# One turn of a fused attention pipeline, its stages put in a new order on every engine

## The edit

The order of the stages in a turn is rewritten on all engines. TQ is split: TC turns the context early in the turn, TX turns qn between UA and UB, each with two sequences to a bank. TT is split too: TA makes the first half of the keys in the turn of the group, and TB the second half at the start of the next turn. T1 and F0 come behind DX, MB and QK; UA, TX and UB come behind F0, ahead of VG, T2 and SC. GA and the scan and split of the decay sums are made at the end of the turn of group n, no more at the start of the next. The statistics of x3 move into the next turn. V now lives from VG(n) past the VG of two later turns, so there are three buffers for it, and the loop's body is unrolled over six turns instead of two. The load of x is issued ahead of the store of x3. In the diff the parts follow each other as sync, tensor, scalar, gpsimd, vector.

```diff
-STAGES = ("GA", "T1", "F0", "DX", "MB", "QK", "W0", "T2", "SC", "UA", "WT", "UB", "O",
-          "TQ", "WG", "VG", "WS", "WU", "TT", "WD")
-NEW, MID, OLD = {"TQ", "TT", "VG"}, {"GA", "DX", "MB", "QK", "UA", "UB"}, {"T1", "F0", "T2", "SC", "WT", "O"}
+STAGES = ("TB", "TC", "DX", "MB", "QK", "T1", "F0", "W0", "UA", "TX", "UB", "WG", "VG", "WS", "T2", "SC",
+          "GA", "WU", "TA", "WT", "O", "WD")
+NEW = {"TC", "TX", "VG", "GA", "TA"}
+MID = {"TB", "DX", "MB", "QK", "UA", "UB"}
+OLD = {"T1", "F0", "T2", "SC", "WT", "O"}
...
-        vg = [sb(f"vg{p}", [P, GB, VG]) for p in range(2)]
+        vg = [sb(f"vg{r}", [P, GB, VG]) for r in range(3)]
...
                     load(z + 3, 1 - p)
+                    load_x(z + 3, 1 - p)
                     store(z)
-                    load_x(z + 3, 1 - p)
...
-                        pe.wait_ge(key_ready, m + 1)
...
-                    if stage == "TQ":
...
-                    if stage == "TT":
...
+                    if stage == "TC":
+                        pe.wait_ge(c_in[p], 8 * (n - p) + 16)
+                        for i in range(GB // 2):
+                            o = open_("TC", i)
                             for c in range(EC):
+                                for k in range(2):
+                                    mm = pe.transpose(o[:, (2 * c + k) * P:(2 * c + k + 1) * P],
+                                                      cg[:, p, 2 * i + k, c * P:(c + 1) * P], ident[:, :])
+                            shut(mm, "TC", i)
+                    if stage == "TX":
+                        for i in range(GB // 2):
+                            o = open_("TX", i)
+                            pe.wait_ge(qn_ready, GB * n + 2 * i + 2)
...
+                    if stage in ("TA", "TB"):
+                        rows_at, turned = (0, qcT[p]) if stage == "TA" else (1, qcT[q])
...
-                            moved("TQ", b)
+                            moved("TC", b // 2)
+                            moved("TX", b // 2)
...
-                        pe.wait_ge(g_ready, 2 * m + 2)
+                        pe.wait_ge(g_ready, 2 * n + 2)
...
-                            shut(pe.matmul(o[:, 0:E], ewT[:, b, :], vg[p][:, b, 0:E],
+                            shut(pe.matmul(o[:, 0:E], ewT[:, b, :], vg[(r + 1) % 3][:, b, 0:E],
...
+                def half_copies(stage, first):
+                    for i in range(GB // 2):
+                        o, done = filled(stage, i)
+                        act.activation(qcT[p][:, first:first + EC, 2 * i:2 * i + 2, :],
+                                       o[:, :].rearrange("p (c b s) -> p c b s", c=EC, b=2), ACT.Copy).then_inc(done, 1)
...
+                    key_copy("TB", keyT[q][:, 1, :])
...
+                    half_copies("TC", EC)
...
+                        act.activation(D[:, b, :, :], o[:, :].rearrange("p (h s) -> p h s", h=NH),
...
+                    normalise(1, x1, z, nrm_ready[0])
+                    turned_copies("T1", x1T)
...
+                        act.activation(qn[:, b, :], xg[:, p, b, :], ACT.Identity, scale=rs[0][:, b:b + 1],
...
+                    products_out("UA")
+                if n is not None:
+                    half_copies("TX", 0)
+                if m is not None:
+                    products_out("UB")
+                if w is not None:
                     store_rows(w)
...
+                if y is not None:
+                    normalise_rows(y)
+                if n is not None:
+                    vg_copy(0)
+                if z is not None:
+                    normalise(2, x2, z, nrm_ready[1])
+                if n is not None:
+                    for b in range(1, GB):
+                        vg_copy(b)
+                if z is not None:
+                    turned_copies("T2", x2T)
...
+                    act.activation(gexp[:, :, :], gabs[:, :, :], ACT.Exp, scale=-1.0).then_inc(g_exp, 1)
...
+                if y is not None:
+                    scale_rows(y, (0, 1))
...
+                    o, done = filled("GA")
...
+                        o, done = filled("SC", b)
...
+                        o, done = filled("WT", b)
...
+                    key_copy("TA", keyT[p][:, 0, :])
...
+                if y is not None:
+                    scale_rows(y, (2, 3))
...
+                    cut(bank, 0)
+                    cut(bank, 1)
                 if n is not None:
                     power(0, n)
                     shifts(0, n)
...
+                if y is not None:
+                    power(3, y)
+                    shifts(3, y)
+                if m is not None:
+                    scale_heads(0)
+                    scale_heads(1)
+                if z is not None:
+                    power(2, z)
+                    shifts(2, z)
...
+                    statistics(0, xg[:, p, :, :], n)
+                if m is not None:
+                    cut_product(0)
+                    cut_product(1)
+                if y is not None:
+                    statistics(3, x3, y)
                 if z is not None:
                     for b in range(GB):
                         o, done = filled("F0", b)
...
                     statistics(2, x2, z)
...
+                if y is not None:
+                    row_steps(y)
...
+                    moved("VG", GB - 1)
+                    dve.tensor_tensor(gates[:, :, :], vg[r][:, :, E:E + 2 * NH],
...
+                    dve.tensor_tensor(heads, heads, hr[:, :].unsqueeze(2).broadcast_to([P, GB * NH, DH]),
...
+                    dve.tensor_tensor(nlf[:, :, 0:16].rearrange("p k (b h) -> p k b h", b=GB),
...
+                        dve.tensor_reduce(negmax[:, b:b + 1], ps[k][:, 0:P], AX.X, ALU.max,
...
+                    dve.tensor_tensor(x1[:, :, :], xg[:, q, :, :], hh[:, :, :], ALU.add).then_inc(x1_ready, 1)
+                if n is not None:
+                    moved("GA", 0)
+                    dve.tensor_tensor_scan(out=am[:, 1, :], data0=am[:, 0, :], data1=am[:, 0, :], initial=-3.0e38,
...
+                    dve.scalar_tensor_tensor(out=spl[p][:, :, :], in0=mid_b[:, :, :], scalar=below[0:96, 1:2],
...
+                    statistics(1, x1, m)
+                if z is not None:
+                    moved("SC", GB - 1)
+                    dve.reciprocal(einv[:, :], esum[:, :]).then_inc(inved, 1)
...
```

More of the change, by code:

```diff
@@ L297, in schedule @@
         def schedule(eng, turn):
-            turn(Banks(FIRST, 0, 0), 0, None, None, None, None, 0)
-            turn(Banks(SECOND, len(FIRST), 0), 1, 0, None, None, None, 1)
+            turn(Banks(FIRST, 0, 0), 0, None, None, None, None, 0, 0)
+            turn(Banks(SECOND, len(FIRST), 0), 1, 0, None, None, None, 1, 1)
             start = len(FIRST) + len(SECOND)
[L302 to L309, removed]
+            turn(Banks(BODY, start, 0), 2, 1, 0, None, None, 0, 2)
+            turn(Banks(BODY, start, ROUNDS), 3, 2, 1, 0, None, 1, 0)
+            with eng.Fori(0, (NG - 4) // 6) as j:
+                for k in range(6):
+                    z = 6 * j + k + 2
+                    turn(Banks(BODY, start, z * ROUNDS), z + 2, z + 1, z, z - 1, z - 2, k % 2, (k + 1) % 3)
+            turn(Banks(NEXT, start, (NG - 2) * ROUNDS), None, NG - 1, NG - 2, NG - 3, NG - 4, 0, NG % 3)
+            turn(Banks(LAST, start + len(NEXT), (NG - 2) * ROUNDS), None, None, NG - 1, NG - 2, NG - 3, 1, (NG + 1) % 3)
         def feed_forward(eng, turn, behind={}):
@@ L324, in feed_forward @@
                 static(g)
-        nothing = Banks([], 0, 0)
         @block.sync
@@ L439, in _, with turn @@
             mm.then_inc(wpe, 1)
-            def turn(bank, n, m, z, y, w, p):
+            def turn(bank, n, m, z, y, w, p, r):
                 q = 1 - p
@@ new lines, in turn @@
+                    if stage == "TX":
+                        for i in range(GB // 2):
+                            o = open_("TX", i)
+                            pe.wait_ge(qn_ready, GB * n + 2 * i + 2)
+                            for c in range(EC):
+                                for k in range(2):
+                                    mm = pe.transpose(o[:, (2 * c + k) * P:(2 * c + k + 1) * P],
+                                                      qn[:, 2 * i + k, c * P:(c + 1) * P], ident[:, :])
+                            shut(mm, "TX", i)
@@ new lines, in turn @@
+                    if stage in ("TA", "TB"):
+                        rows_at, turned = (0, qcT[p]) if stage == "TA" else (1, qcT[q])
+                        o = open_(stage)
+                        for c in range(EC):
+                            mm = pe.matmul(o[:, :], GT[:, c, rows_at * P:(rows_at + 1) * P],
+                                           turned[:, EC + c, :, :].rearrange("p b t -> p (b t)"),
+                                           start=(c == 0), stop=(c == EC - 1))
+                        shut(mm, stage)
@@ L666, in _, with scale_rows, normalise_rows, whole_rows @@
                            scale=1.0 / 16.0).then_inc(wcopy, 1)
```

(195 more changed lines are left out.)

232 lines of the change are left out of this document (42 added, 190 removed).

## What the kernel has to compute

```python
x = x + mlstm(layernorm(x), ctx, ctx)        # 4 heads; gates from q, k, v; causal decay matrix D
x = x + layernorm(x) @ (ternary(W0) * scale).T
q = layernorm(x) @ Wq; k, v = split(ctx @ Wkv)
x = x + softmax(q @ k.T / 16) @ v
h = layernorm(x)                             # int8-like rows, ternary weights
x = x + bitlinear(silu(bitlinear(h, Wg)) * bitlinear(h, Wu), Wd)

# in mlstm, per head
log_fg = log_sigmoid(fg); cs = cumsum(log_fg)
log_D = cs - shifted(cs).T + ig.T, causal;  D = exp(log_D - max(log_D))
C = (q @ k.T / 8) * D
h = C / max(|sum(C)|, exp(-max(log_D))) @ v;  h = head_layernorm(h) * (1 + out_w)
```

## Where the time went without the edit

| what | before |
|---|---|
| time, median of 3 runs (lowest to highest) | 816.94 us (810.99 to 819.92) |
| the profiled execution's own time | 810.74 us |
| its span | 808.9 us |
| mean granted TensorE clock | 0.972 of full speed |
| TensorE matmul busy | 713.7 us (88%) |
| VectorE busy | 610.2 us (75%) |
| ScalarE busy | 584.3 us (72%) |
| GpSimd busy | 425.2 us (53%) |
| chain that ended last, by engine | PE 43%, DVE 32%, ACT 12%, issue 7%, POOL 3% |

### Profiler output for the unedited kernel

How to read it: one execution, slowest core, us unless ns; L and a number is a source line. 1 busy time by engine, 2 the same in 40 slices (tenths; PEclk the granted TensorE clock), 3 DMA queues, 4 the chain that set the end, 5 groups by cost and what they waited for, 6 DMA issues and landing times.

```text
span 808.9 us, 16362 instructions
## 1 busy us (share of the span) xinstructions
PE 713.7 (88%) x4942; PEld 528.2 (65%) x4942; DVE 610.2 (75%) x1620; ACT 584.3 (72%) x1298; POOL 425.2 (53%) x629
## 2 busy tenths in 40 slices
PE   3877989989999899998998989984678899999996
PEld 2675776767768677676776776863435566666664
DVE  4584867877778778786787877875468799999995
ACT  2455677777877778777787787773656788888885
POOL 6653545545446364554655545544034566666665
PEclk9889999999999999999999999997799999999999
DMA  9101102121121211211202111100412233433421
GB/s 300 39 2 53 52 28 79 33 74 53 39 78 39 65 52 39 86 36 60 78 13 91 52 39 52 39 14 27 130 52 70 82 109 94 124 88 110 128 65 61
DMA packets 72622, 55.06 MB, mean 68 GB/s; under 512 B 20093, under 2 KB 72318, under 8 KB 72582
## 3 DMA queue, kind: packets, MB, share of 16 engines
q1 hardware_dynamic: 64134, 50.37, 19.7%
q10 hardware_dynamic: 8448, 4.20, 1.8%
HBM read 29.39 MB, written 20.97 MB: 62 GB/s over the span
## 4 chain that ended last, share of the span: by engine, by line
PE 43%; DVE 32%; ACT 12%; issue 7%; POOL 3%; DMA 1%; SPq 0%; DVEq 0%; ACTq 0%; POOLq 0%
PE bank L609 10%; DVE st L1018 8%; PE bank L574 8%; PE bank L559 7%; PE bank L626 5%; ACT nrm L702 4%; PE bank L582 4%; PE bank L567 4%; DVE C L1221 3%; DVE x L1163 3%; PE bank L618 3%; DVE hh L1176 2%; DVE x L1179 2%; DVE hmax L1224 2%; DVE mv L1021 2%
## 5 line engine op out<-in xcount | busy, mean ns | idle before, releaser
L609 PE MATMUL bank<-WGU,fqT 128*128 128x512 bf16 x512 | 126.1, 386 | 12.2 <-ACT D L808 5.1
L894 POOL TENSOR_TENSOR rs<-ve,minus_half 128x4 f32<-128x4 f32 x64 | 79.7, 1246 | 86.5 <-DVE ve L1024 85.1
L702 ACT ACTIVATE nrm<-x,shift,rs 128x256 f32<-128x256 f32 x128 | 66.5, 590 | 46.6 <-POOL shift L901 44.9
L567 PE MATMUL bank<-ident,nrm 128*128 128x128 f32 x256 | 55.0, 303 | 50.9 <-ACT nrm L702 44.0
L1221 DVE SCALAR_TENSOR_TENSOR C<-bank,fback,D 128x1024 f32<-128x1024 f32 x64 | 82.1, 1284 | 17.8 <-ACT D L808 12.6
L909 POOL TENSOR_SCALAR_AFFINE_SELECT D<-D 128x512 f32<-128x512 f32 x64 | 41.1, 666 | 100.1 <-ACT D L740 100.1
L609 PEld LDWEIGHTS bank<-WGU,fqT 128*128 128x128 bf16 x512 | 48.9, 99 | 65.8 <-DVE C L1221 15.8
L923 POOL TENSOR_TENSOR hh<-us,head_scale 128x256 f32<-128x256 f32 x64 | 44.0, 697 | 82.6 <-ACT usq L764 82.6
L808 ACT ACTIVATE D<-bank,fback 128x1024 f32<-128x1024 f32 x64 | 71.3, 1114 | 21.0 <-PE bank L609 20.2
L812 ACT ACTIVATE fhT<-bank 128x1024 f16<-128x1024 f16 x64 | 65.5, 1023 | 21.6 <-PE bank L618 20.8
L1224 DVE TENSOR_REDUCE hmax<-C 128x1 f32<-128x1024 f32 x64 | 78.1, 1220 | 2.2
(11 more groups left out here) (174 smaller groups left out, 1693.0 us busy)
## 6 DMA issues: line engine op xcount, KB each, us to landing
out_dram<-x SPq DMA_DIRECT2D x32, 512.0 KB, 3.0
xg<-in_x_dram SPq DMA_DIRECT2D x16, 512.0 KB, 3.3
cg<-in_ctx_dram SPq DMA_DIRECT2D x16, 512.0 KB, 3.4
rows_q<-fq ACTq DMA_DIRECT2D x16, 256.0 KB, 2.3
xg<-out_dram SPq DMA_DIRECT2D x8, 512.0 KB, 4.6
cg<-out_dram SPq DMA_DIRECT2D x8, 512.0 KB, 4.9
raw<-in_L_ffn_w_gate_dram SPq DMA_DIRECT2D x1, 1024.0 KB, 8.0
x<-in_L_ffn_w_up_dram SPq DMA_DIRECT2D x1, 1024.0 KB, 10.5
```

What stands on the lines that cost most here:

```text
L567: mm = pe.transpose(o[:, c * P:(c + 1) * P], nrm[:, b, c * P:(c + 1) * P], ident[:, :])
L609: mm = pe.matmul(ps[k + half], fqT[:, s, c, :], WGU[:, c, which, half * 512:(half + 1) * 512], start=(c == 0), stop=(c == EC - 1))
L702: act.activation(nrm[:, b, :], src[:, b, :], ACT.Identity, scale=rs[i][:, b:b + 1], bias=shift[i][:, b:b + 1]).then_inc(done, 1)
L894: pool.tensor_tensor(rs[i][:, :], ve[i][:, :], minus_half[:, 0:GB], ALU.pow).then_inc(rstd[i], 1)
```

## Measured

Change in run time: -5.8%.

| what | after |
|---|---|
| time, median of 4 runs (lowest to highest) | 768.41 us (765.57 to 770.9) |
| before, beside it, 4 runs | 815.35 us (810.99 to 819.92) |
| ratio to before | 0.9423, 95% interval 0.9359 to 0.9487 |
| the profiled execution's own time, its span | 770.9 us, 769.2 us |
| TensorE matmul busy | 698.3 us (91%) |

The change takes off 5.8%. Forecast were 794 us, range 784 to 810.

The account below looks back on a forecast made before the run. TensorE was taken to bound the kernel, at about 31.2 us a turn: 1.8 us saved over 14 turns, 25 us, less some 2 us for start and drain, gives 816.9 - 23 = 794 us, range 784 to 810.

Parts of the forecast that it names:

- the engine to be filled: Steady turn: TensorE is busy 30.7 of 33.0 us, so the change can win its idle time, 2.3 us a turn.
- T2 was to be covered by UA, TX, UB and VG: Between F0 and T2 the new order puts these four stages, about 10 us, to cover the wait for normalised x2.
- The work itself stays: TensorE keeps the same matmuls and copies, with transposes only grouped otherwise; 30.7 us busy a turn.
- Three waits: TensorE idles for x2 ahead of T2, x1 ahead of T1, and nlf (8.8 us over nine turns); nearly all should go.
- 0.5 us stays for new, small waits: Idle time left in each new TensorE turn, at GA and at T2's copies, giving about 31.2 us a turn.
- The start and the drain gain nothing, 2 us worse: Outside the 14 steady turns no gain was expected; some 2 us were taken off the 25 us won.
- The rival: VectorE's tail, about 11 us with 1.5 us slack: VG's copies 3 us later give 34 us turns, 831 us; slower chance 0.08.

## Looking back

### Why the prediction was right in its direction and wrong in its size

The forecast was 794 us and the kernel took 768.4 us. The cause of the gain is that in the new order TensorE has other matmuls to do ahead of T2 and T1, whose inputs are long in coming, and so neither waits for them nor is fed by them row by row. A steady turn fell from 33.0 to 30.2 us. Start to start on TensorE, QK to T2's first transpose took 3.13 us before, and QK to the stage behind it takes 1.99 us now (1.14 us less); T2's transposes themselves 0.83 us less; T1's with the gap to F0 0.94 us less; GA and the gaps on both sides of it 1.1 us less; TQ 0.25 us less. That is 4.3 us. A new wait at GA gives 1.4 us back and WT takes 0.2 us more, which leaves 2.7 of the 2.8 us.

- **TensorE was called the engine to be filled: right.** Its share of the chain that ended last rose from 43% to 66%.
- **T2 was to be covered by UA, TX, UB and VG: right, and it is the largest single part,** 1.97 of the 4.3 us. With T2 and SC put back ahead of UA in the new kernel, straight behind F0 and so with no cover at all, the turn took 42.7 us and the kernel 957.6 us: 5.12 us of idle time behind F0 and 4.21 us ahead of GA, and about half the clock after each. The 12.5 us a turn are more than this cover brought, as the kernel before had DX, MB and QK there.
- **But the parts are not worth their sum, nor each its own.** With T2, SC, WT and O moved late in the old kernel (TQ between UA and UB, the new x's statistics and load ahead, three buffers of V, and T1, F0, the decay sums and the keys where they were) the kernel became slower, 858.5 us against 815.8 us: UA stood right behind QK and waited 1.30 us for VectorE's cut products, WT 1.79 us for the exponentials. T1 and F0 behind QK cover the first, GA and half of the keys cover the second. Taking T1 and F0 back ahead of DX in the new kernel cost 4.0 us a turn (34.2 us, 836.4 us); taking the decay sums back to the start of the turn cost 0.8 us (31.0 us, 779.2 us). The halving of the keys was not tried by itself.
- **"The work itself stays", with 30.7 us busy as the floor of a turn: here the prediction failed.** It took the busy time for work. The eight transposes of T2 stood in the profile as one busy piece of 1.89 us; fed without waiting they take 1.07 us, and T1's 1.26 us. ScalarE delivered a row every 0.5 us, and the timeline showed no gap between the transposes that waited for rows. With vaug held back as well, so that all waits are gone, a turn takes 28.8 to 28.95 us and TensorE is busy through all of it, so the floor was 1.8 us lower than the one used. The forecast turn was 31.2 us (30.7 busy, 0.5 idle), the measured one 30.2 us (29.0 busy, 1.2 idle): over 14 turns 14 us of the 26 us missed.
- **"Three waits", with 8.8 us over nine turns for nlf: in part misread.** Those 8.8 us stood on the weight loads. TensorE's matmuls show no wait ahead of GA before, as the last key matmuls still ran; the idle time between matmuls was at T2 (1.07 us) and T1 (0.55 us).
- **"0.5 us stays for new, small waits": too little.** The wait at GA alone is 1.18 us. It comes from VectorE's four gate instructions, which the new order put beside GpSimd's vaug: 2.2 us together there, 0.7 us without it; in the kernel before vaug came later and they took 0.7 us as well. With vaug held back until nlf is written the kernel took 750.0 us. The Trainium skill, "SBUF — State Buffer", section "Who interferes with whom", says that VectorE and GpSimd contend for a shared pair of ports, for example when VectorE reads two SBUF inputs while GpSimd reads SBUF. The trace agrees for gates and gabs beside vaug (0.43 and 0.54 us against 0.19 and 0.18 us), but not for gabs in the kernel before, which ran beside GpSimd's power of four columns and kept 0.17 us.
- **"The start and the drain gain nothing, 2 us worse": nearly right as a sum, by luck.** The drain is 7.0 us shorter, as x1 of the last group is made under T2 to O instead of behind them: the wait ahead of that group's T1 fell from 11.65 to 2.90 us. The start is 7.8 us longer: with as many matmuls in it TensorE was busy for 51.4 us at a granted clock of 0.84, and before for 45.7 us at 0.92. The turn behind it is 6.6 us shorter (37.0 us before, with a wait of 3.6 us ahead of its T1), where a steady turn gains 2.8 us. One jump back of the longer loop costs 4.5 us. The second phase, which the diff hardly touches, is 1.9 us shorter.
- **The rival, that VectorE's tail behind VG frees x3's banks too late for the next DX and MB: did not happen.** DX follows TC without a gap in the steady turns. Its price did not follow from its own terms: 3 us more against 1.5 us of slack make 32.7 us of the forecast turn of 31.2 us, not 34 us.
- **What stays open.** The pair of traces accounts for 40 us, while the medians lie 47 us apart. The forecast started from a median of 816.9 us and reckoned with a trace whose execution was 6 us shorter, and the traced execution after was 2.5 us longer than its median: 9 us of the 26 us missed. Why the second phase is shorter, and which change makes the start longer, was not tried.

### What to carry to other kernels

A busy share is no floor: look at the duration of one block of like matmuls with its input ready, and take the difference to the block that is fed row by row as idle time. In a pipeline of in-order engines, list for each stage how long its input takes and which matmuls stand in between, and judge an order by all of these gaps together; moving one stage opens the gap of its neighbour. Then look for a GpSimd instruction beside a chain of short VectorE ones that something waits for.

### What the runs showed of the hardware

- The granted clock fell to half behind long waits of TensorE: 0.57 in the 4.7 us behind an idle stretch of 5.1 us and 0.50 in the 5.6 us behind one of 4.2 us, where the steady turns of the changed kernel, with one wait of 1.2 us each, kept 1.00. In the old kernel with T2 to O late, of two turns one after the other with the same waits of 1.3, 1.8 and 0.8 us, one kept 1.00 and took 34.6 us, and the other had 0.79 and 0.81 in two stretches and took 37.9 us. The readings of 0.50 and 1.00 are the levels of 1.2 and 2.4 GHz. The Trainium skill, "TensorE: Matmul & The Clock Gate", section "What's actually happening", says that the gate knows only these two levels, so a mean between them is a stretch that has both; the traces show nothing against it. The lower clock makes idle time dear: putting T2 back in the new kernel cost 12.5 us a turn, of which 8.15 us are the two waits (5.12 + 4.21, less the 1.18 us that GA waited already); the rest is the slower clock and T2's feeding row by row.
- Short VectorE instructions beside GpSimd's vaug took 0.43 to 0.67 us instead of 0.18 to 0.19 us, also one with a single input (gneg, 0.52 us). Beside GpSimd's power of 16 columns, 2.90 us long, short ones with a single input kept their 0.16 to 0.18 us.
- At the jump back of the loop with six turns in its body TensorE stood still for 2.9 us and VectorE for 3.2 us; the loop with two turns showed nothing of it, with 32.9 to 33.1 us at every interval between turns. TensorE's timeline after, at that place:

```profile
317.55 3.36 PE L524 MATMUL bank<-qcT,GT 128*128 128x512 f32 x4 [2.87 <-issue]
```

The interval is 34.7 us instead of 30.2 us, and at the same place it is 34.0 us instead of 28.8 us with vaug held back. The four matmuls behind the gap run at half clock (3.36 us, where they take 1.88 us elsewhere). The instruction queues moved 1.00 MB in the whole run against 0.49 MB before; whether the loading of the instructions is the cause was not tried.
